# Segment maxima over 768 list columns at once, from row tiles of two joined PSUM banks

### What is the reference?

```python
h = (x_flat @ W_gat).reshape(M, HEADS, NUM_EXPERTS)        # HEADS = NUM_EXPERTS = 4
e = leaky_relu(a_src[src] + a_dst[dst], negative_slope=0.2)
e_max = segment_max(e, dst, num_segments=M)
ee = exp(e - e_max[dst])
denom = segment_sum(ee, dst, num_segments=M)
agg = segment_sum(h[src] * alpha[:, :, None], dst, ...)     # alpha = ee / denom
scores = layernorm(agg).reshape(M, HEADS, NUM_EXPERTS).mean(1)
# the two best of four experts, softmax over their scores
for ei in range(NUM_EXPERTS):
    hh = gelu(x @ W1[ei] + b1[ei])
    out = out + g[..., None] * (hh @ W2[ei] + b2[ei])
```

### What was edited?

The four row tiles of one bank each become two tiles of two joined banks. The two 384-column products of a block and head are written to the last 384 columns of the first bank and the first 384 of the second, so that they lie side by side, and one instruction takes the maximum over all 768. The step that joined two half maxima goes. A product pair now waits for the maximum two before it. The product that spreads the levels (`spread_am`) is issued in two halves. The sequences of the three engines are rearranged around this: on VectorE the logits come after all four heads of block 0 and ahead of the gate ranks; on TensorE the second layer of a block starts earlier in three of four cases; on ScalarE the last mask comes before the last activation.

```diff
-        MX = NTRI * HEADS
+        MX = UB * HEADS
-        NAS = HEADS
+        NAS = 2
+        BANK = 512
+        SPAN = slice(BANK - TRI * P, BANK + TRI * P)
-            junk = tsb("junk", [P, 4, TRI * P], BF16)
-            mx = tsb("mx", [P, UB, 2, HEADS])
+            junk = tsb("junk", [P, 2, TWO], BF16)
+            mx = tsb("mx", [P, UB, HEADS])
-            as_ps = [... psum_tensor(f"as_rows{k}", [P, EXP * D], F32) ... for k in range(NAS)]
+            as_ps = [... psum_tensor(f"as_rows{k}", [P, 2 * BANK], F32) ... for k in range(NAS)]
...
-                def spread_as(i, tri, heads):
+                def spread_as(i, b, heads):
                     pe.wait_ge(s_tpc, i + 1)
                     for h in heads:
-                        n = i * MX + tri * HEADS + h
+                        n = i * MX + b * HEADS + h
                         if n >= NAS:
                             pe.wait_ge(s_mx, n - NAS + 1)
-                        nc.tensor.matmul(as_ps[h][:, 0:TRI * P], part_sel[:, tri, h, :], asT[:, i % 2, :],
-                                         start=True, stop=True).then_inc(s_as, 1)
+                        for k in range(2):
+                            at = SPAN.start + k * TRI * P
+                            mm = nc.tensor.matmul(as_ps[n % NAS][:, at:at + TRI * P], part_sel[:, 2 * b + k, h, :],
+                                                  asT[:, i % 2, :], start=True, stop=True)
+                        mm.then_inc(s_as, 1)
...
-                def spread_am(i):
+                def spread_am(i, blocks):
-                    for t in range(UT):
+                    for t in range(blocks[0] * TPB, (blocks[-1] + 1) * TPB):
...
# TensorE, the sequence of a batch after the change
+                    rows(0, 0, 1)
                     first(0)
+                    level(0, 1)
+                    rows(0, 2)
+                    level(2, 3)
+                    rows(0, 3)
                     turn_now(0)
+                    rows(1, 0)
                     first(1)
+                    rows(1, 1)
                     turn_now(1)
+                    second(0, front)
+                    rows(1, 2)
                     first(2)
+                    second(0, back)
+                    rows(1, 3)
                     turn_now(2)
+                    rows(2, 0)
                     first(3)
+                    rows(2, 1)
                     first(4)
+                    rows(2, 2)
                     second(1, front)
+                    rows(2, 3)
                     second(1, back)
                     first(5)
+                    rows(3, 0)
                     if behind:
                         gather_sum(i - 1)
                     second(2, front)
+                    rows(3, 1)
+                    second(2, back)
                     if ahead:
                         turn_as(i + 1)
                     first(6)
+                    rows(3, 2)
+                    second(3, front)
+                    rows(3, 3)
+                    second(3, back)
                     first(7)
...
# ScalarE
+                    masked(2)
                     activate(7)
-                    masked(2)
...
# VectorE
-                def maxima(i, tri):
+                def maxima(i, b, heads):
-                            out=junk[:, h, :], in0=as_ps[n % NAS][:, 0:TRI * P],
-                            in1=maskT[:, i % 2, tri * TRI:(tri + 1) * TRI, :].rearrange("q t p -> q (t p)"),
+                            out=junk[:, n % 2, :], in0=as_ps[n % NAS][:, SPAN],
+                            in1=maskT[:, i % 2, b * TPB:(b + 1) * TPB, :].rearrange("q t p -> q (t p)"),
...
-                    link(v.tensor_tensor(m, mx[:, :, 0, :], mx[:, :, 1, :], ALU.max))
-                    link(v.tensor_tensor(m, m, blk(floor_max, i, slice(None)), ALU.max))
+                    link(v.tensor_tensor(m, mx[:, :, :], blk(floor_max, i, slice(None)), ALU.max))
...
-                    highest(0)
+                    highest(0, 0, 1, 2, 3)
+                    if behind:
+                        logits(i - 1)
                     if group is not None:
                         gate_ranks(group)
-                    if behind:
-                        logits(i - 1)
-                    highest(1)
-                    highest(2)
+                    highest(1, 0, 1)
                     if behind:
                         payload(i - 1)
-                    highest(3)
+                    highest(1, 2, 3)
                     if behind:
                         residue(i - 1, 1)
                     if group is not None:
                         gate_shares(group)
-                    highest(4)
+                    highest(2, 0, 1)
                     if behind:
                         residue(i - 1, 2)
                     gated(0)
                     if ahead:
                         hots(i + 1)
-                    highest(5)
+                    highest(2, 2, 3)
                     if ahead:
                         sources(i + 1)
                     gated(1)
-                    highest(6)
+                    highest(3, 0, 1)
                     if behind:
                         sums(i - 1)
-                    highest(7)
                     gated(2)
+                    highest(3, 2, 3)
                     if now:
                         top(i)
```

More of the change, by code:

```diff
@@ L1116, in adj_ffn_kernel @@
         NTP = UT // TP8
-        MX = NTRI * HEADS
+        MX = UB * HEADS
         ND = HE + HEADS
+        TWO = 2 * TRI * P
         NG = 4
@@ L1124, in adj_ffn_kernel @@
         NHB = 3
-        NAS = HEADS
+        NAS = 2
+        BANK = 512
+        SPAN = slice(BANK - TRI * P, BANK + TRI * P)
+        assert TPB == 2 * TRI
         LAST_BLOCKS = -(-LAST_ROWS // P)
@@ L1188, in adj_ffn_kernel @@
             gate = tsb("gate", [P, GB, EXP])
-            as_ps = [two.enter_context(nc.psum_tensor(f"as_rows{k}", [P, EXP * D], F32)) for k in range(NAS)]
+            as_ps = [two.enter_context(nc.psum_tensor(f"as_rows{k}", [P, 2 * BANK], F32)) for k in range(NAS)]
             AMC = UT * 2 * HEADS
@@ L1197, in adj_ffn_kernel @@
             out_ps = two.enter_context(nc.psum_tensor("experts", [P, EXP, D], F32))
-            OUTS = [out_ps] + [t[:, :].rearrange("p (e d) -> p e d", e=EXP) for t in as_ps]
+            OUTS = [out_ps] + [t[:, k * BANK:(k + 1) * BANK].rearrange("p (e d) -> p e d", e=EXP)
+                               for t in as_ps for k in range(2)]
             SPARE_FROM = (NB - PAIR) * UB
@@ L1371, in spread_am @@
                                                   skip_group_check=True)
-                    mm.then_inc(s_ame, 1)
+                    if blocks[-1] == UB - 1:
+                        mm.then_inc(s_ame, 1)
                 def gather_sum(i):
@@ L1426, in first, with rows @@
                             layer1(mine, f)
-                    def rows(tri, heads):
+                    def rows(b, *heads):
                         if now:
-                            spread_as(i, tri, heads)
+                            spread_as(i, b, heads)
                     def turn_now(k):
@@ L1434, in turn_now, with level @@
                             turn_hot(i, k)
-                    rows(0, (0, 1, 2, 3))
-                    if behind:
-                        spread_am(i - 1)
+                    def level(*of):
+                        if behind:
+                            spread_am(i - 1, of)
+                    rows(0, 0, 1)
                     first(0)
-                    rows(1, (0,))
+                    level(0, 1)
+                    rows(0, 2)
+                    level(2, 3)
+                    rows(0, 3)
@@ L1441, in body @@
                     turn_now(0)
-                    rows(1, (1, 2))
+                    rows(1, 0)
                     first(1)
-                    rows(1, (3,))
-                    rows(2, (0,))
+                    rows(1, 1)
                     turn_now(1)
-                    rows(2, (1, 2))
+                    second(0, front)
+                    rows(1, 2)
                     first(2)
-                    rows(2, (3,))
-                    rows(3, (0,))
+                    second(0, back)
@@ L1451, in body @@
+                    rows(1, 3)
                     turn_now(2)
-                    rows(3, (1, 2))
+                    rows(2, 0)
                     first(3)
[L1454 to L1458, removed]
+                    rows(2, 1)
                     first(4)
-                    rows(4, (3,))
-                    rows(5, (0, 1, 2))
+                    rows(2, 2)
@@ L1462, in body @@
                     second(1, front)
-                    rows(5, (3,))
+                    rows(2, 3)
                     second(1, back)
-                    rows(6, (0,))
                     first(5)
+                    rows(3, 0)
                     if behind:
                         gather_sum(i - 1)
-                    rows(6, (1, 2))
```

(31 more changed lines are left out.)

### What did one profiled run look like?

The page is one execution under the profiler, slowest core; times in us unless marked ns, Lnnn a source line. Parts: engine busy times, 40 slices in busy tenths (PEclk is TensorE's granted clock), DMA queues, the critical chain, the costliest instruction groups (busy, mean ns, idle before and its releaser), DMA issues. The chain is left out here.

```text
span 2654.3 us, 35640 instructions
## 1 busy us (share of the span) xinstructions
PE 2283.2 (86%) x10080; PEld 1276.1 (48%) x10080; DVE 2025.2 (76%) x3564; ACT 1062.1 (40%) x2939; POOL 1039.0 (39%) x1007
## 2 busy tenths in 40 slices
PE   4498999899899999999999999993477887877877
PEld 4133333334343446555556556573235554555545
DVE  8699999999898975555555555542578888888885
ACT  3101111111111126666657566583244444444442
POOL 6300000000000047776776761003777777666400
PEclk9699999999999999999999999996679988888898
DMA  6699999999999999999999999955122222221210
GB/s 132 167 263 267 263 260 261 252 273 275 252 285 259 280 281 237 221 245 222 218 236 234 219 223 253 211 138 114 10 50 58 42 50 58 57 54 36 55 37 15
DMA packets 872051, 468.79 MB, mean 177 GB/s; under 512 B 83233, under 2 KB 863601, under 8 KB 871362
## 3 DMA queue, kind: packets, MB, share of 16 engines
q1 hardware_dynamic: 444386, 246.59, 39.3%
q10 hardware_dynamic: 396192, 211.20, 34.5%
q0 software_dynamic: 31296, 8.92, 3.5%
HBM read 449.33 MB, written 17.20 MB: 176 GB/s over the span
## 5 line engine op out<-in xcount | busy, mean ns | idle before, releaser
L806 PE MATMUL acc<-turned,h_items 128*128 128x512 f32 (+1 forms) x3120 | 1393.7, 595 | 64.8 <-DVE turned L1058 63.4
L1058 DVE STREAM_TRANSPOSE turned<-raw 128x2048 f32<-128x2048 f32 (+3 forms) x360 | 876.1, 2434 | 302.1 <-PE acc L806 232.8
L806 PEld LDWEIGHTS acc<-turned,h_items 128*128 128x128 f32 x3120 | 576.3, 193 | 743.5 <-issue 571.5
L719 POOL DMA_INDIRECT edge_lists<-pay,slot x480 | 471.3, 982 | 919.7 <-DVEq L373 751.3
L1323 POOL DMA_INDIRECT gath<-node_table,source x480 | 494.2, 1030 | 180.5 <-issue 144.2
L924 ACT ACTIVATE side_lane<-iota_lane,lane_edge 128x128 bf16<-128x128 bf16 x1472 | 443.0, 387 | 149.3 <-DVE turned L1058 80.8
L1688 DVE CUSTOM_DVE_ANT_0 junk<-as_rows,maskT 128x384 bf16<-128x384 f32 x640 | 323.3, 553 | 71.7 <-PE as_rows L1359 66.8
L767 PEld LDWEIGHTS hist_ps<-side_lane,hot_blk 128*80 128x80 bf16 x1472 | 240.4, 238 | 73.2 <-issue 69.1
L767 PE MATMUL hist_ps<-side_lane,hot_blk 128*80 128x128 bf16 x1472 | 228.0, 301 | 6.5 <-ACT side_lane L924 6.5
L1359 PE MATMUL as_rows<-asT,part_sel 96*128 96x384 bf16 x640 | 192.3, 367 | 46.5 <-DVE mx L1688 43.9
L1391 PE MATMUL hid<-yTu,w_sb 128*128 128x512 f32 (+1 forms) x320 | 196.4, 699 | 19.3 <-ACT hidden L1543 17.3
(11 more groups left out here) (269 smaller groups left out, 1858.9 us busy)
## 6 DMA issues: line engine op xcount, KB each, us to landing
raw<-in_adj_dram SPq DMA_DIRECT2D x456, 256.0 KB
raw<-in_adj_dram ACTq DMA_DIRECT2D x456, 256.0 KB
raw<-in_adj_dram ACTq DMA_DIRECT2D x228, 320.0 KB
raw<-in_adj_dram SPq DMA_DIRECT2D x228, 320.0 KB
lane_bc<-edge_lanes SPq DMA_DIRECT2D x20, 768.0 KB, 4.8
edge_lists<-pay,slot POOLq DMA_INDIRECT x480
gath<-node_table,source POOLq DMA_INDIRECT x480, 2.5
x_rows<-x ACTq DMA_DIRECT2D x20, 256.0 KB, 4.6
```

Source lines behind the costliest of these rows:

```text
L719: nc.gpsimd.indirect_dma_start(lists, bass.IndirectOffsetOnAxis(ap=slot[:, j:j + 1], axis=0), pay[:, j:j + 1], None, bounds_check=NBLK * C ...
L806: mm = nc.tensor.matmul(acc[par][:, 0:cols], h_items[:, COFF[c] + b, :], t[:, 0:cols // 32, b, :], start=False, stop=False, skip_group_che ...
L1058: v.transpose(turned[:, c % NT, 0:n].rearrange("p (g w) -> p g w", g=groups), span[:, 0:groups, piece * nb * 32:(piece + 1) * nb * 32]).th ...
```

### What were the times without the change?

| | |
|---|---|
| median of 3 runs | 2656.41 us |
| the profiled execution, its time | 2656.15 us |
| its span in the profile | 2654.3 us |
| mean granted TensorE clock | 0.935 |
| TensorE busy, whole span | 2283.2 us (86%) |
| VectorE busy, whole span | 2025.2 us (76%) |
| the 640 maxima (L1688) | 323.3 us, 553 ns each |
| their spread products (L1359), 640 | 192.3 us, 367 ns each |
| combine (L1755), 296 | 103.4 us, 349 ns each |

### What was predicted before the run?

The prediction took the joint stage's end to be set by a chain passing between VectorE and TensorE, with VectorE holding most of the work: 2656 - 28 us of removed work + 5 us of waits = 2633 us, range 2608 to 2658.

### Did it help?

New time over old: 1.0191, so slower.

The changed kernel took 2708.69 us (median of 4 runs, 2698.99 to 2716.05), the kernel before 2656.98 us in the same set (2655.9 to 2659.03). The ratio is 1.0191, with a 95% interval of 1.0157 to 1.0226: 52 us slower, where 23 us faster was forecast. The profiled execution is the fastest of the four (2698.99 us), so the traces differ by 43.0 us of span.

What follows compares the result with a forecast made beforehand.

Steps and rivals of the forecast that it cites:

- about 24 us of fixed parts: Joint stage, VectorE: 320 maxima of 768 columns instead of 640 of 384, each saving 0.075 us, 24 us in all.
- the dropped joining step another 4: Closing chain on VectorE: its dropped first step saves about 0.2 us in each of 20 steps, about 4 us.
- let gain and loss in waits nearly cancel: Joint stage: shorter TensorE waits nearly offset VectorE stalls and later logits, leaving a small loss of 5 us.
- expected shorter waits of TensorE: Joint stage: overlapping the second layer's last block and splitting the level product should shorten TensorE's waits; no separate size given.
- strongest way to the other side: Coarser hand-over stalls VectorE 80 us, less 60 us there before and hidden work; ends at 2668 us; slower 0.12.
- The forecast's 28 us: Joint stage, VectorE: work removed by wider maxima and the dropped closing-chain step, 28 us at most.
- expected gain from overlapping the last block's second layer with the last maxima: Joint stage: second layer's last block overlaps the last maxima instead of following, shortening TensorE's waits; no separate size given.

### Why was the prediction wrong?

**The saved work was there.** It was forecast that joining two 384-column maxima saves about 24 us of fixed parts on VectorE and the dropped joining step another 4. The maxima now start 0.88 us apart, where two old ones took 0.95, and VectorE's busy time fell by 26.0 us (2025.2 to 1999.2), 23.5 us of it in the joint stage. This step held.

**The failed step is the one that let gain and loss in waits nearly cancel, with a net loss of 5 us.** VectorE's waits grew by 70 us: 50.8 us for row products (66.8 to 117.6) and 18.9 us for ScalarE's copy of the first payload part (2.7 to 21.6). The prediction had seen part of the first: an expert half (half of a block's second expert layer, a bias product and eight others) of about 1 us between two row products leaves VectorE only 0.87 us of queued work. But it laid that to two row tiles in place of four, not to the order, and expected shorter waits of TensorE to make up for it. The trace shows 62.3 us of stalls at three places against 10.8 us right behind such halves before, while all other waits for row products stayed (56.0 us before, 55.3 us after). Its strongest way to the other side counted 80 us of such stalls, but took 60 us off for waits that were there before, and those stayed. That sum doesn't come out either: 2656 - 28 + 80 - 60 is 2648 us, not the 2668 us that it gives. The measured time is 2708.7 us.

**The main cause of the loss is the new order on TensorE, which puts an expert half that waits for a combine ahead of the row products of three heads.** In the kernel before, two of these halves stood ahead of only one 384-column product each, and the third behind all of them; now each stands ahead of a whole pair. TensorE runs its sequence in the order in which it is written, as its timeline shows, so a pair of row products whose tile has long been free stands behind a half that can't start before VectorE has combined the previous block; VectorE then finishes its one queued maximum and stands still, 1.02 to 1.34 us each time in block 3 and mostly 1.54 us in block 2. With these three pairs of row products moved ahead of their halves, and nothing else changed, the kernel took 2637.4 us instead of 2708.7, and VectorE's wait for row products fell from 117.6 to 43.1 us. With the new order of all engines and the old narrow tiles it took 2700.7 us, 1.5% above the kernel before, so the loss doesn't need the wide tiles.

**The wide tiles are a small part.** With the old order and wide tiles the kernel took 2666.9 us, 0.3% above the kernel before. VectorE's wait for row products rose by 27.3 us to 94.1, and ate the saved work. Whether that comes from a maximum that must wait for both of its products, or from tiles that come free only whole, was not tried. The forecast's 28 us was therefore not to be had by the wide maximum with the old order. In the new order with the three pairs moved the kernel is 0.8% faster than before; how much of that is the wide maximum and how much the order is open, as no run had that order with the narrow tiles.

**No term of the sum was for TensorE's clock, and it carries half of the loss or somewhat more.** In the changed kernel, after 2.29 us idle, TensorE ran at 1.2 GHz: eight expert products showed 2.08 us instead of 1.16, and VectorE stalled 1.54 us behind them. With unread products in the idle time before them, the eight showed 1.16 us and that stall was gone. Time at half clock (at 1.2 GHz) in the joint stage rose from 204 to 314 us (granted clock 0.87 and 0.81). With unread products in TensorE's two long idle times and every placement kept, the changed kernel took 2658.4 us, 50 us less; unread products in the idle times of the kernel before gave 2633.7 us, 26 us less. So at nearly the same clock (0.93 and 0.95) the change costs 25 us, and without the help 52 us. The two causes are not apart from each other: the three pairs of row products moved ahead also took the time at half clock from 314 to 181 us. The Trainium skill, page "TensorE: Matmul & The Clock Gate", section "HAM oscillation — how this bites in real kernels", describes a kernel in which each burst of matmuls is followed by a wait for a transfer, so that the next burst starts cold, and reckons the penalty as half of the throttled time. The trace agrees with the pattern, with VectorE's combine as what is waited for. The size is lower here: 50 us for some 204 us less at half clock is a quarter. A likely reason, not shown, is that part of that time was idle or off the path that sets the end.

**The expected gain from overlapping the last block's second layer with the last maxima did not show.** TensorE's waits for combines and for free row tiles came to 113.0 us before and 115.4 us after: 9 us less for combines, 11 us more for row tiles. The order moved the wait and did not shorten it.

**The new wait for ScalarE's copy** (1.03 us in nearly every batch, 21.6 us over the span) stayed when the three pairs of row products were moved (21.5 us). It comes with the new order and not with the wide tiles: it is 23.1 us in the new order with narrow tiles and 2.7 us in the old order with wide ones. Which of the moved pieces makes it was not tried, nor what it is worth.

### What carries over to other kernels?

Don't put an instruction that waits for another engine ahead of one that this other engine needs next and that could already run: issue the feed first, then the piece that waits. Before counting a saving on the fuller engine, follow each hand-over of the new order and compare the work queued behind it with the length of what stands in between. And price TensorE's idle time twice, once as the wait and once as the half clock after it; unread products in the idle time are a quick way to measure the second part.

### What was not expected of the hardware?

About 1,000 unread 128x128 products made the changed kernel 50 us faster and the kernel before 26 us faster, although TensorE was already busy for 77% of the joint stage. After an idle time of 2.29 us, with one of 0.67 us shortly before it, the granted clock was 0.50 for 6 us. And the effects don't add. The pair of row products of block 2 moved ahead of its expert half gave 38 us, the two pairs of block 3 gave 54 us, and all three 71 us. Between two kernels that both had TensorE's idle time filled, all three gave 27 us.
